# Routing the experts inside the masked cross attention, batch by batch

## The chip, the cores and the metric

The kernel runs on one core of a Trainium2 chip. Times are device microseconds of one execution, the median of several; lower is better. Four compute engines (TensorE, VectorE, ScalarE, GpSimd) and SyncE (SP), which starts most transfers, each run their own instructions in a fixed order and wait for each other by semaphores. An engine whose next instruction waits does nothing else meanwhile.

## What is computed

Five layers with residuals on x of 8 batches of 512 rows of 256 values: causal self attention, cross attention to a context of 64 rows per batch, a mixture of depths, self attention, and, last, cross attention with a mask and a mixture of 8 experts. Only the last two matter here:

```python
x = x + xattn(layernorm(x), ctx, ctx, mask, ...)        # 16 heads of 16
x = x + ffn(layernorm(x))

def ffn(x):                                             # U = 1024, E = 8, top 2
    logits = einsum('bsd,ed->bse', x, w_router)
    top_vals, top_idx = top_k(logits, 2)
    weights = softmax(top_vals)
    h = gelu(einsum('eud,bsd->bseu', w_up, x) + b_up)
    down = einsum('edu,bseu->bsed', w_down, h) + b_down
    return sum over the 2 chosen experts of weight * down
```

Only the chosen experts are computed: 8,192 (row, expert) pairs are sorted into tiles of 128 rows of one expert, at most 71 of them.

## The kernel before

The last stage is two functions, each with its own block of instructions per engine and a barrier behind it.

`cross_attention` (from L937) runs over 8 batches in a software pipeline. TensorE follows a list written out by hand (`order(b)`), whose steps are, for batch b of the main loop: `S` scores of a quarter of the heads (L1385, L1390), `M` the products for the row maxima of batch b+1 (L1373), `xt` the transposes of the normalised rows and `q` the query product of batch b+2, `PV` probabilities times values (L1401), `ot` the outputs turned back (L1344), `ob` the normalised outputs turned again (L1350), `e` the output product (L1358), and `v` the value rows of batch b+1 (L1335). ot1 is the step ot with index 1, M3 the fourth M, M(1,1) the second M of batch 1. S, M and PV have PSUM banks of their own. All others share `general`, two banks in turn: before each use TensorE waits until the use two places earlier in the list has been read (`bank_read(*uses[m - 2])`).

VectorE has its own order: `maxima` (adds the mask, L1231, and reduces, L1234), `normalise` of the outputs (L1242, L1246), `statistics` and `layer_norm` (L1206) of batch b+3, `add` of the residual (L1253), `valued`, `next_statistics` for the layer norm ahead of the experts. GpSimd makes `shift` (L1080, two halves per batch), the keys spread per head (L1071, `spread_keys`), the inverse deviations and the bias addition (L1090). ScalarE takes exponentials and copies from PSUM (`turned_back`, `copy_out`).

`mixture_of_experts` (from L2529) then normalises all rows (L2799), stores them to DRAM, and forms the router's logits batch by batch. One long chain of VectorE steps chooses the two best experts of all rows at once, ranks them by two products with 0/1 matrices, and gives each pair a place. A one-hot product on TensorE (L2975) builds the table of which row goes where. SP loads up and down weights (8 MB each) and stores x to the output meanwhile. Then 71 tiles run in a loop: GpSimd gathers 128 rows by an indirect transfer (L2711), TensorE turns them (L2986) and makes the up product (L2996), ScalarE the gelu, TensorE the down product (L3006), VectorE copies weights (L2906) and weighs the result, and GpSimd adds it into the output by an accumulating indirect transfer (L2720).

## Time and profile before

| | us |
|---|---|
| Median of 3 runs | 2469.56 (2465.19 to 2472.19) |
| Span of the profiled execution | 2460.5 |
| A middle batch of the masked cross attention | 27.76 |
| Last residual of batch 7 to the first expert product | 98.81 |
| 71 expert tiles, to the last product | 517.13 |

The profiled execution has no time of its own beside its span; the median is 9.1 us above the span, which is what lies around it. Times in rows are us from the span's start. A row of a timeline merges instructions of one kind that follow each other; "x8" is how many. A bracket at its end is the idle time of that engine ahead of it and what ended that.

### The profile page before, as it was taken

To read this page: it belongs to the slowest core of one execution; us is meant where nothing else is said; L and a number is where in the kernel's file an instruction comes from. 1 tells how busy PE (TensorE), PEld (TensorE's weight loads), DVE (VectorE), ACT (ScalarE), POOL (GpSimd) and SP (SyncE) were. 2 spreads that over 40 slices of the span, in tenths; PEclk is the share of its full clock that TensorE was granted. 3 is DMA by queue.
4 is the path that set the end of the run, shared out by engine and by line. 5 is a ranking of instruction groups with operands and counts; after the bars stand their busy time and mean duration, and the time that the engine had idled before them with its cause. 6 is when DMAs were issued, how large, how long until landed. Compare 5 with 4: busy or idle time off the path is not lost. (4 is left out here: it accounts for less than half of the span.)

```text
span 2460.5 us, 43406 instructions
## 1 busy us (share of the span) xinstructions
PE 2217.1 (90%) x13480; PEld 1390.6 (57%) x13481; DVE 1407.9 (57%) x3651; ACT 1184.3 (48%) x2803; POOL 823.4 (33%) x976
## 2 busy tenths in 40 slices
PE   7899998788986799899999999889985899999998
PEld 5344443354645566533333333345553799999997
DVE  4676776335864443577777777366655534343443
ACT  1666666523542563277777777523323433333332
POOL 3333333244432321333332321055431433333333
PEclk8999999899998899999999999999998999999999
DMA  6344434113220410323333333100009122222221
GB/s 163 105 134 130 137 126 129 48 48 129 90 80 34 114 42 1 97 82 99 105 104 95 104 100 100 56 10 10 9 19 381 51 34 36 34 36 34 36 34 23
DMA packets 160820, 196.94 MB, mean 80 GB/s; under 512 B 27238, under 2 KB 121104, under 8 KB 160528
## 3 DMA queue, kind: packets, MB, share of 16 engines
q1 hardware_dynamic: 145008, 175.47, 22.6%
q0 software_dynamic: 13680, 17.84, 4.4%
q10 hardware_dynamic: 1968, 1.60, 0.5%
q8 instruction: 84, 1.38, 0.2%
q14 instruction: 80, 0.66, 0.1%
HBM read 124.83 MB, written 70.12 MB: 79 GB/s over the span
## 5 line engine op out<-in xcount | busy, mean ns | idle before, releaser
L510 ACT ACTIVATE self_probs<-self_score_ps 128x512 f32<-128x512 f32 (+3 forms) x1024 | 472.3, 516 | 245.8 <-PE self_score_ps L878 240.9
L678 DVE TENSOR_REDUCE self_neg_max<-self_max_ps 128x1 f32<-128x512 f32 x512 | 328.2, 684 | 121.6 <-PE self_max_ps L867 117.8
L867 PE MATMUL self_max_ps<-self_k_stack,self_q_stack 96*128 96x512 bf16 (+3 forms) x1024 | 344.1, 343 | 42.1 <-DVE self_neg_max L675 30.6
L878 PE MATMUL self_score_ps<-self_q_stack,self_k_stack 99*128 99x512 bf16 (+3 forms) x1024 | 337.3, 344 | 14.6 <-ACT self_probs L510 13.3
L2784 ACT ACTIVATE x_stream<-experts_up_ps,experts_bias_now 128x128 f32<-128x128 f32 x568 | 161.9, 368 | 351.9 <-PE experts_up_ps L2996 351.9
L675 DVE CUSTOM_DVE_ANT_0 self_masked<-self_max_ps,self_later 128x256 f32<-128x256 f32 (+3 forms) x512 | 229.2, 487 | 120.8 <-PE self_max_ps L867 98.6
L2996 PEld LDWEIGHTS experts_up_ps<-experts_tileT,x_stream 128*128 128x128 f32 x2272 | 267.4, 194 | 5.2 <-issue 1.6
L2996 PE MATMUL experts_up_ps<-experts_tileT,x_stream 128*128 128x128 f32 x2272 | 267.8, 277 | 1.3 <-DVE x_stream L2906 1.3
L3006 PE MATMUL experts_down_ps<-experts_down,x_stream 128*128 x1136 | 256.8, 379 | 0.0
L893 PE MATMUL self_out_ps<-self_probs,self_values 128*32 128x512 f32 (+3 forms) x2048 | 234.3, 530 | 12.6 <-POOL self_probs L366 6.5
L878 PEld LDWEIGHTS self_score_ps<-self_q_stack,self_k_stack 99*128 99x128 bf16 x1024 | 98.2, 98 | 253.9 <-ACT self_probs L510 184.5
L3006 PEld LDWEIGHTS experts_down_ps<-experts_down,x_stream 128*128 128x128 f32 x1136 | 210.4, 190 | 25.7
L2720 POOL DMA_INDIRECT out_dram<-experts_result,experts_token_now x71 | 112.6, 1586 | 314.8 <-issue 278.3
L867 PEld LDWEIGHTS self_max_ps<-self_k_stack,self_q_stack 96*128 96x128 bf16 x1024 | 100.1, 98 | 191.8 <-DVE self_neg_max L675 71.7
L366 POOL TENSOR_SCALAR_AFFINE_SELECT self_probs<-self_probs 128x512 f32<-128x512 f32 x128 | 81.2, 635 | 215.3 <-ACT self_probs L510 215.3
L2904 DVE COPY experts_tileT<-experts_turn_ps 128x256 f32<-128x256 f32 x71 | 30.1, 424 | 190.0 <-PE experts_turn_ps L2986 190.0
L803 PE MATMUL self_general<-self_xnT,self_wqk 128*128 128x512 f32 x256 | 124.4, 612 | 1.7 <-ACT self_xnT L458 1.7
L2906 DVE COPY x_stream<-experts_up 128x2048 f32 x71 | 92.9, 1309 | 31.9 <-issue 31.9
L360 POOL TENSOR_TENSOR self_parts<-self_rest,self_parts 128x512 bf16<-128x512 f32 x64 | 74.4, 1165 | 104.5 <-ACT self_parts L486 104.5
L373 POOL CAST self_shift_parts<-self_neg_max 128x16 bf16<-128x16 f32 x64 | 15.7, 245 | 226.9 <-DVE self_neg_max L678 146.9
L893 PEld LDWEIGHTS self_out_ps<-self_probs,self_values 128*32 128x32 f32 x2048 | 40.7, 108 | 87.9 <-issue 53.7
L1080 POOL TENSOR_TENSOR crossx_shifts<-crossx_neg_max,crossx_mask_in 128x2048 f32<-128x2048 f32 x16 | 58.0, 3626 | 92.9 <-DVE crossx_neg_max L1234 92.9
(338 smaller groups left out, 3730.4 us busy)
## 6 DMA issues: line engine op xcount, KB each, us to landing
self_parts_dram<-self_parts SPq DMA_DIRECT2D x64, 384.0 KB, 2.7
self_q_stack<-self_parts_dram SPq DMA_DIRECT2D x384, 64.0 KB, 2.3
self_k_stack<-self_parts_dram SPq DMA_DIRECT2D x360, 64.0 KB, 2.3
self_out_dram<-self_o_raw SPq DMA_DIRECT2D x60, 256.0 KB, 2.1
crossx_out_dram<-crossx_o_raw SPq DMA_DIRECT2D x16, 512.0 KB, 2.7
experts_up<-moe_up_dram SPq DMA_DIRECT2D x8, 1024.0 KB, 9.2
experts_down<-moe_down_dram SPq DMA_DIRECT2D x8, 1024.0 KB, 10.5
self_o_now<-self_out_dram SPq DMA_DIRECT2D x30, 256.0 KB
```

The costliest lines, as they stand in the source:

```text
L510: act.activation(probs[:, GH * ((4 * n + j) % PROBS) + h, 0:w], score_ps[:, (16 * n + i) % 3, 0:w], ACT.Exp).then_inc(exp_done, 1)
L675: dve.tensor_tensor_reduce(masked[:, i % 2, 0:w], max_ps[:, i % 2, 0:w], later[:, S - w:S], -1.0, -NEG, ALU.add, ALU.min, neg_max[:, n % 2 ...
L678: dve.tensor_reduce(neg_max[:, n % 2, t, h:h + 1], max_ps[:, i % 2, 0:w], AX, ALU.max, negate=True).then_inc(max_read, 1)
L803: last = pe.matmul(general[:, bank("p", b, i)], wqk[:, k, COLUMNS[i]:COLUMNS[i] + P], xnT[:, k], start=(k == 0), stop=(k == KD - 1))
L867: last = pe.matmul(max_ps[:, i % 2, 0:w], q_stack[0:ROWS, h, P * t:P * t + P], k_stack[0:ROWS, h, 0:w], start=True, stop=True)
L878: last = pe.matmul(score_ps[:, m % 3, 0:w], k_stack[0:KROWS, head, P * j:P * j + P], q_stack[0:KROWS, head, S - w:S], start=True, stop=True)
L893: last = pe.matmul(out_ps[32 * h:32 * h + 32, S - w:S], values[:, b % 2, j, GH * g + h], probs[:, GH * ((4 * n + j) % PROBS) + h, 0:w], st ...
L2720: pool.indirect_dma_start(out=out.rearrange("b s d -> (b s) d"), out_offset=bass.IndirectOffsetOnAxis(ap=token_now[:, slot:slot + 1], axis=0),
L2784: act.activation(hidden[:, slot, u], up_ps[:, 2 * slot + u // 4, P * (u % 4):P * (u % 4) + P], ACT.Gelu, bias=bias_now[:, slot, u:u + 1]). ...
L2906: dve.tensor_copy(up_now[:, slot].rearrange("p k u -> p (k u)"), of(up, e)).then_inc(weights_copied, 1)
L2996: last = pe.matmul(up_ps[:, 2 * slot + u // 4, P * (u % 4):P * (u % 4) + P], up_now[:, slot, k, P * u:P * u + P], tileT[:, slot, k], start ...
L3006: last = pe.matmul(down_ps[:, slot, 0:D], hidden[:, slot, u], down[:, bass.ds(e, 1), D * u:D * u + D].rearrange("p o d -> p (o d)"), start ...
```

## The change

The routing moves into the cross attention. While batch b is in the main loop, batch b-2 is normalised, turned, multiplied by the router, and its choices are made, ranked and scattered to a table in DRAM; counts of the batches before are held for the ranks. Batches 6 and 7 are routed behind the loop. The table has a region of 4,096 entries per expert; an entry is (row read, row written, gate), preset to "nobody" for the second. In the tile loop each tile's 128 entries are loaded by SP, four tiles ahead. The up weights of experts 0 to 5 are loaded by SP inside the loop, the down weights by ScalarE's queue near its end, and up weights 6 and 7 when the experts start. Several buffers of the cross attention now lie in the space of the expert weights. Output and normalised rows are stored batch by batch.

TensorE's list, the new steps (nt: transposes of the rows, lg: logits, lt: logits turned, rk: ranks):

```diff
-            steps += [("ot", b - 1, 3)] * last + [("q", b + 2, 0)] * next2
+            steps += [("ot", b - 1, 3)] * last + [("q", b + 2, 0)] * next2 + [("nt", b - 2, 0)] * route
             steps += [("S", b, 2)]
-            steps += [("q", b + 2, 1)] * next2 + [("M", b + 1, 2)] * more + [("ob", b - 1, 1)] * last + [("PV", b, 0)]
-            steps += [("e", b - 1, 0)] * last
+            steps += [("nt", b - 2, 1)] * route + [("q", b + 2, 1)] * next2 + [("M", b + 1, 2)] * more + [("lg", b - 2, 0)] * route
+            steps += [("ob", b - 1, 1)] * last + [("PV", b, 0)]
+            steps += [("lt", b - 2, 0)] * route + [("e", b - 1, 0)] * last
             steps += [("S", b, 3)]
             steps += [("ot", b, 0)] + [("e", b - 1, 1)] * last + [("M", b + 1, 3)] * more
-            steps += [("ot", b, 1)] + [("v", b + 1, 0)] * more
+            steps += [("ot", b, 1)] + [("rk", b - 2, 0)] * route + [("v", b + 1, 0)] * more
...
-        closing += [("e", B - 1, 0), ("e", B - 1, 1)]
+        closing += [("e", B - 1, 0), ("e", B - 1, 1), ("nt", B - 2, 0), ("nt", B - 2, 1), ("lg", B - 2, 0), ("lt", B - 2, 0), ("rk", B - 2, 0)]
+        closing += [(what, B - 1, i) for what, i in (("nt", 0), ("nt", 1), ("lg", 0), ("lt", 0), ("rk", 0), ("tt", 0), ("ti", 0))]
```

VectorE's order (each step of the choices waits for the one before):

```diff
+                dve.wait_ge(r_ready, E + 12)
                 for b in range(B):
...
                         maxima(b + 1, 0)
+                    if route:
+                        rows_normalised(b - 2)
...
                         add(b - 1, 0)
+                    if route:
+                        choose_first(b - 2)
                     normalise(b, 0)
                     if b >= 1:
                         add(b - 1, 1)
                     if next3:
                         layer_norm(b + 3)
+                    if route:
+                        choose_second(b - 2)
                     if more:
                         maxima(b + 1, 3)
                     normalise(b, 1)
+                    if route:
+                        weigh_choices(b - 2)
+                        place_choices(b - 2)
...
                 normalise(B - 1, 3)
+                rows_normalised(B - 2)
                 add(B - 1, 0)
                 add(B - 1, 1)
                 next_statistics(B - 1)
+                choose_first(B - 2)
+                choose_second(B - 2)
+                rows_normalised(B - 1)
+                weigh_choices(B - 2)
+                place_choices(B - 2)
+                choose_first(B - 1)
+                choose_second(B - 1)
+                weigh_choices(B - 1)
+                place_choices(B - 1)
+                lay_out_tiles()
```

GpSimd (20 constants behind the second bias addition, then the loop):

```diff
                 add_bias(1)
+
+                pool.memset(vacant, 0.0).then_inc(r_ready, 1)
...
                 for b in range(B):
+                    if b >= 2:
+                        next_deviation(b - 2)
...
                         spread_keys(b + 3)
+                    if b == 3:
+                        pool.wait_ge(table_ready, 16)
+                    if b >= 3:
+                        scatter(b - 3)
                     if b + 1 < B:
                         shift(b + 1, 1)
-                    if b >= 2:
-                        next_deviation(b - 2)
                 next_deviation(B - 2)
+                scatter(B - 3)
                 next_deviation(B - 1)
-                pool.wait_ge(next_rstd, B)
+                scatter(B - 2)
+                scatter(B - 1)
...
+                def scatter(b):
+
+                    pool.wait_ge(routed, ROUTED * b + ROUTED)
+                    for k in range(2):
+                        for t in range(TT * b, TT * b + TT):
+                            pool.indirect_dma_start(out=ex.table, out_offset=bass.IndirectOffsetOnAxis(ap=ex.slot_of[:, k, t:t + 1], axis=0),
+                                                    in_=ex.entry[:, k, t], in_offset=None).then_inc(ex.scattered, 16)
```

ScalarE at the end of the loop, SP in the experts, and VectorE ahead of and in the tile loop:

```diff
+                act.wait_ge(score_full, SETS * B)
+                for e in range(6):
+                    act.dma_start(*ex.down_move(e)).then_inc(ex.weights_loaded, 16)
                 turned_back(B - 1, 0)
                 copy_out(B - 1, 1)
+                act.wait_ge(pv_full, 2 * B)
+                for e in range(6, E):
+                    act.dma_start(*ex.down_move(e)).then_inc(ex.weights_loaded, 16)
                 turned_back(B - 1, 1)
+                for b in (B - 2, B - 1):
+                    rows_copied(b, 0)
+                    rows_copied(b, 1)
+                    logits_kept(b)
+                    logits_turned(b)
+                    odds_taken(b)
...
+                sp.wait_ge(ex.scattered, 16 * 2 * B * TT)
+                for i in range(ENTRIES):
+                    bring_entries(i, i)
+                for e in range(6, E):
+                    sp.dma_start(*ex.up_move(e)).then_inc(last_loaded, 16)
...
+                for i in range(3):
+                    locate(i, i)
+                dve.wait_ge(ex.stored, 16 * B)
+                dve.wait_ge(ex.weights_loaded, 16 * (2 * E - 2))
+                dve.wait_ge(last_loaded, 32)
                 prepare(0, 0)
                 prepare(1, 1)
...
+                def tile(i, at):
+                    if not isinstance(i, int) or i + 2 < TILES:
+                        prepare(i + 2, at + 2)
+                    if not isinstance(i, int) or i + 3 < TILES:
+                        locate(i + 3, at + 3)
+                    weigh(i, at)
...
     with ExitStack() as ctx:
...
+        ex = Experts(nc, ctx, i["moe_router"], i["moe_up"], i["moe_bu"], i["moe_down"], i["moe_bd"], i["out"])
+        cross_attention(nc, c, "crossx1", *cross_weights("x1", i), i["ctx_t"], i["ctx_twice"], i["mask"], ex)
+        mixture_of_experts(nc, c, ex)
+        nc.clear_and_free_semaphores(ex.made)
+        nc.all_engine_barrier()
```

Six steps choose the first expert, nine the second (with counts), three make the gates and four the places, 22 in all. The old one-hot table, its products and the old routing chain are gone.

## Rows read from the trace of the kernel before

**Rows 1.** Windows: stretch, its us, each engine's busy us, TensorE clock, DMA share, GB/s.

```profile
1699.86:1727.62 27.76, 26.90 (x173) 16.16 (x172) 18.90 (x45) 9.79 (x12) 14.13 (x9) 1.00 0.04 11
1783.16:1805.38 22.22, 22.22 (x158) 13.92 (x156) 16.12 (x33) 7.23 (x8) 8.47 (x4) 1.00 0.00 1
1805.38:1834.96 29.58, 24.23 (x169) 15.29 (x167) 12.18 (x38) 9.34 (x11) 7.35 (x7) 1.00 0.00 1
1834.96:1933.77 98.81, 58.05 (x288) 37.35 (x289) 56.86 (x174) 38.15 (x93) 29.74 (x53) 0.82 0.76 269
1933.77:2450.90 517.13, 516.97 (x3546) 487.30 (x3546) 201.21 (x491) 168.84 (x638) 180.94 (x140) 0.99 0.21 34
```

**Rows 2.** TensorE's timeline, a batch's end: start, us, engine, line, [idle before <-releaser].

```profile
1723.38 1.89 PE L1358 MATMUL crossx_general<-crossx_wo,crossx_oT 128*128 128x256 f32 x8
...
1726.76 1.03 PE L1335 MATMUL crossx_general<-crossx_wv,crossx_ctx_one 128*128 128x256 f32 x4
1727.62 1.04 PE L1385 MATMUL crossx_score_ps<-ident,crossx_shifts 128*128 128x128 f32 x8
...
1730.58 0.63 PE L1350 MATMUL crossx_general<-ident,crossx_o_norm 128*128 128x128 f32 x4 [0.86 <-DVE crossx_o_norm L1246]
```

**Rows 3.** Timeline of VectorE over the same stretch.

```profile
1725.38 0.69 DVE L1253 TENSOR_TENSOR x_stream<-crossx_general,x_stream 128x512 f32<-128x512 f32 x1 [1.08 <-PE crossx_general L1358]
1725.99 1.37 DVE L1206 TENSOR_SCALAR crossx_xn<-x_stream,crossx_mean_var,crossx_rstd 128x256 f32<-128x256 f32 x4
1727.27 1.28 DVE L1231 TENSOR_TENSOR crossx_with_mask<-crossx_max_ps,crossx_mask_in 128x512 f32<-128x512 f32 x2
...
1730.01 0.42 DVE L1246 TENSOR_TENSOR crossx_o_norm<-crossx_general,crossx_r_sums 128x256 f32<-128x256 f32 x1
```

**Rows 4.** VectorE's timeline in the routing: two steps, one after the other.

```profile
1883.33 0.19 DVE L2827 TENSOR_TENSOR experts_gap<-experts_best 128x32 f32<-128x32 f32 x1
1883.55 0.42 DVE L2829 TENSOR_TENSOR experts_chosen<-experts_first,experts_second 128x256 f32<-128x256 f32 x1
```

**Rows 5.** Timeline of the masked stage's opening, three engines.

```profile
1626.55 1.29 DVE L1231 TENSOR_TENSOR crossx_with_mask<-crossx_max_ps,crossx_mask_in 128x512 f32<-128x512 f32 x2 [2.95 <-PE crossx_max_ps L1373]
...
1629.39 1.14 PE L1373 MATMUL crossx_max_ps<-crossx_k_blocks,crossx_q 64*128 64x256 f32 x8
...
1631.61 2.35 POOL L1090 TENSOR_TENSOR x_stream<-x_stream,crossx_out_bias 128x1024 f32<-128x1024 f32 x1
```

**Rows 6.** Timeline of GpSimd: the first and last of the routing's own constants.

```profile
1839.26 0.57 POOL L2682 MEMSET experts_count<- 128x32 f32 x8 [1.15 <-POOLq L1418]
...
1841.74 0.29 POOL L2693 TENSOR_SCALAR_AFFINE_SELECT experts_earlier<-experts_earlier 128x128 f32<-128x128 f32 x1
```

**Rows 7.** Timeline of GpSimd over the stretch of rows 2.

```profile
1729.89 3.62 POOL L1080 TENSOR_TENSOR crossx_shifts<-crossx_neg_max,crossx_mask_in 128x2048 f32<-128x2048 f32 x1 [4.70 <-DVE crossx_neg_max L1234]
```

**Rows 8.** Groups by line, GpSimd: count, busy us, mean ns, idle before.

```profile
L2711 POOL DMA_INDIRECT experts_tile_rows<-expert_rows_dram,experts_source_now x72 | 72.1, 1001 | 30.5 <-PE experts_turn_ps L2986 20.3 <-DVE experts_source_now L2888 8.7 <-issue 1.5
...
L2720 POOL DMA_INDIRECT out_dram<-experts_result,experts_token_now x71 | 112.6, 1586 | 314.8 <-issue 278.3 <-DVE experts_result L2917 21.2 <-DVE experts_source_now L2888 13.3
```

**Rows 9.** Timelines of the queues that start transfers: SP's, and ScalarE's in stage 1.

```profile
1895.16 2.63 SPq L2676 DMA_DIRECT2D experts_down<-moe_down_dram  x1
...
31.35 2.77 ACTq L570 DMA_DIRECT2D self_k_stack<-self_parts_dram  x6
```

**Rows 10.** Timeline of the front of the expert tiles and of the last batch.

```profile
1824.00 0.63 PE L1350 MATMUL crossx_general<-ident,crossx_o_norm 128*128 128x128 f32 x4 [1.13 <-DVE crossx_o_norm L1246]
...
1927.46 1.25 POOL L2711 DMA_INDIRECT experts_tile_rows<-expert_rows_dram,experts_source_now  x1 [3.24 <-DVE experts_source_now L2888]
...
1933.77 2.47 PE L2996 MATMUL experts_up_ps<-experts_tileT,x_stream 128*128 128x128 f32 x10 [1.26 <-DVE x_stream L2906]
```

**Rows 11.** Timeline of VectorE beside GpSimd in the opening.

```profile
1611.52 6.15 DVE L1206 TENSOR_SCALAR crossx_xn<-x_stream,crossx_mean_var,crossx_rstd 128x256 f32<-128x256 f32 x4
```

**Rows 12.** Groups by line, the page: the copy ahead of each expert tile.

```profile
L2906 DVE COPY x_stream<-experts_up 128x2048 f32 x71 | 92.9, 1309 | 31.9 <-issue 31.9
```

More of the change, by code:

```diff
@@ L1046, in _, with load @@
                 sp.dma_start(out_bias[:], bias_o).then_inc(rest_loaded, 16)
-                for b in range(B):
+                sp.dma_start(router, ex.w_router.rearrange("(k p) e -> p k e", p=P)).then_inc(router_loaded, 16)
+                def load(b):
                     wait(sp, v_full, b - 1)
```

668 lines of the change are left out of this document (349 added, 319 removed).

## The prediction

> **What bounds the kernel now.** I read the last stage only; nothing ahead of it changes. First its windows, for who is busy where [rows 1]: a middle batch of the masked cross attention takes 27.76 us with TensorE busy 26.90 (batches 2 to 5 all show 27.8), batch 6 takes 22.22 with TensorE busy 22.22, batch 7 to its last residual 29.58. TensorE bounds this part; VectorE is busy 18.90 of 27.76. Then comes a front of 98.81 us until the first expert product, with 269 GB/s moving: normalising, routing, the one-hot table and all weight loads. The 71 expert tiles take 517.13 us with TensorE busy 516.97, and nothing of that product is changed. So the change can win in the front alone, and can lose in the batches.
>
> Second, the timelines of a batch's end, because new work is put there. The reader is to see the one idle of the batch, 0.86 us ahead of ob: ob waits for a VectorE chain that starts when product e,1 ends (1725.27) and runs add, layer norm, maxima 3, normalise 1, to 1730.43 [rows 2, 3]. That chain is 5.16 us long, and TensorE covers most of it with M3, ot1, v and S0.
>
> **The change part by part**, as differences to the profiled execution (span 2460.5 us; the runs' median lies 9.1 us above, and I add the sum to the median).
>
> Work per routed batch. TensorE: 8 transposes at the price of those in S0 (8 in 1.04) [rows 2], so 0.9; logits, 16 passes of 128 columns, 0.5 if the four column groups overlap fully and 1.7 if not at all, I take 1.4, since the passes of one group follow each other; one transpose 0.1; five small rank products 0.3. VectorE: four row normalisations 1.37 like L1206 [rows 3], and 22 steps that wait for each other. Two such steps start 0.22 apart [rows 4], so 4.8. VectorE would be busy 25 of 27.8, which still fits; the order is what costs.
>
> The general bank has two halves, and each use waits until the use two places before was read. In the old order v (the value rows of the next batch) came two places after e,1. Now rk stands between, so v comes two places after ot1 and waits for normalise 1, the end of the VectorE chain. In that chain nine steps of choose_second are put ahead of maxima 3: 9 x 0.22 = 2.0, chain 7.2. And v (0.86, from 1726.76 to 1727.62) and S0 (ob would be free to start 2.1 later) no longer lie beside the chain but behind it: 3.0. Together ob comes 5.0 later. Ahead of it TensorE has its own 0.9 + 1.4 + 0.1, and nt0 waits 1.0 for normalise 3 of the batch before, which old q1 met two products later. Sum 8.4 per batch. Choose_first costs nothing: it stands in the 1.1 to 1.8 us that VectorE idles before add and normalise 0 (the 1.08 in rows 3). With that cover gone it would cost its 1.3. Batches 2, 3, 4: 25.2. Batches 5 and 6, walked the same way, have no layer norm (and 6 no queries or transposes of a later batch to lie beside the waits): 7.9 and 9.9. Batch 7 to ob: 5.5. Total 48.5. Bounds per batch: 6.5 (logits at 0.5 and shorter steps) and 9.5.
>
> Opening. VectorE now waits, before maxima of batch 1, for all constants that GpSimd makes, and GpSimd begins them after its second bias addition, at 1631.61 + 2.35 [rows 5]. The routing's old constants took 2.77 us from 1839.26 to 1842.03 [rows 6]; without two of them and with two larger memsets I take 4.0 (3 to 5). VectorE gets on at 1637.9 in place of 1626.55. M(1,1) waits for its first half, at 1639.2 in place of 1629.39: +9.8 (8.8 to 10.8). Nothing covers it, as TensorE is the bound and its order is fixed; behind it queue q, S and all the rest.
>
> GpSimd. Eight scatters per batch stand between spreading the keys and the second shift, in the place where GpSimd idles 4.70 before a shift of 3.62 [rows 7]. The trace has no plain scatter: a gather takes 1.00 us and an accumulating one 1.59 [rows 8], with 0.3 between. I take 1.3 apiece, like the gather, for it adds nothing and checks no bound; both ends 1.1 and 1.9. Eight are 10.4. In the longer batch (36.1) the keys are spread 8.4 ahead of the next S0, so the scatters end 2.0 and the shift 5.6 after it; S2, which needs the shift, comes 13 after. So nothing in the batch, but rows_normalised waits for GpSimd's next deviation at 6.9, just when VectorE is ready. At 1.9 apiece two batches lose 4.4 each and the end 9.6, together 18; at 1.1 the end gains 3.
>
> SP's loads and stores lie beside TensorE's work: 11 GB/s there now [rows 1]. The loads that ScalarE starts do not. A 1 MB load of 1 KB rows held SP's sequencer 2.63 us once its queue was full; six small loads took ScalarE's 2.77 [rows 9], 0.46 each. Six down loads follow the last exponential; the first two find an empty queue, four wait: about 12 us, in which turned_back and copy_out of batch 7 stand behind them, two more loads ahead of the last turned_back. From ob at 1824.00 [rows 10] to the last residual it was 10.96; I get 11 more (2 if the queue takes all eight, 14 at most). TensorE idles 12 us there. The old front, idle in places, shows a granted clock of 0.82 [rows 1], between the levels of 1.2 and 2.4 GHz; at the lower one the two last output products (1.89 each [rows 2]) cost as much again, and I add 4 (0 to 6).
>
> Front. After the last residual, batches 6 and 7 are routed one after the other: 9.9 to the choices placed for batch 6 and 17.9 for batch 7. GpSimd scatters 6, then 7: 9.9 + 10.4 + 10.4 = 30.7, the barrier 1.15 [rows 6]. Then the last scatter's landing, entry loads, and gather to first product (6.31 from 1927.46 to 1933.77 [rows 10]) make about 42. Two up loads at 2.63 each stand behind the entry loads; with their landing and the copy they end at 46. So 46 in place of 98.8: -52.8 (-58 to -47). One more clearing and barrier at the end: +1.
>
> Expert tiles: an entry load and one cast per tile replace three small copies; with TensorE at 516.97 of 517.13 that is hidden, worth nothing either way.
>
> Sum: 48.5 + 9.8 + 11 + 4 - 52.8 + 1 = +21.5, so **2491 us**.
>
> **The rivals.** A, faster: VectorE's chain doesn't bind and each routed batch costs only TensorE's own 2.7 us. For it: VectorE idles 9 us of every batch. Against it: the idle lies elsewhere than at the batch's end. Six batches 16, opening 9.8, front -52.8, ScalarE 2, end 1: -24, so 2446. It turns to faster where a routed batch costs under 4.6 us.
>
> B, a lock between VectorE and GpSimd. Four tensor_scalars took 6.15 us beside two GpSimd instructions [rows 11], against 1.37 [rows 3]. If layer norm or the choices meet scatters in the same manner, batches 3 to 6 pay 4.8 each: +19, so 2510. The Trainium skill (SBUF — State Buffer, Who interferes with whom) says that of the two engines the first to start holds the shared ports for its whole instruction; by that rule the scatters' descriptors would hold VectorE too, and the 6.15 agrees with the rule for GpSimd's compute.
>
> C, the tile loop: the lookup of the next rows now stands behind the weights copy of 1.31 us [rows 12], so the gather starts later and shares GpSimd with the accumulation. Should a tile lose 1 us, 71 lose 71: 2562. Against it: the gather has most of a 7.3 us tile.
>
> D, the change doesn't shorten the front as meant: 13 MB still move after batch 7, 34 us at 2.63 per MB. If they come behind the routing and not beside it, the front is 60 and the time 2505.
>
> **How the numbers follow.** Forecast 0.62, its own range 2470 to 2512: batches -10 to +6, ScalarE and clock -13 to +5, scatters -3 to +18, not all at once. A 0.17, B 0.10, C 0.05, D 0.06. 0.3% (7.4 us) is about what a measurement can tell from no change. Faster is A alone, 0.17; within 0.3% is the lower edge of the forecast, 0.13; slower 0.70. The range 2456 to 2526 takes in the forecast, B, D and the upper edge of A.
>
> **What would show it.** Right: middle batches of 35 to 37 us, with TensorE's longest idle ahead of v (L1335), released by o_norm; M(1,1) some 10 us late; ScalarE's transfers of 2.6 us between its last exponential and o_raw; a front near 46 that ends on scatters and up loads. Wrong: middle batches under 32 (A), layer norms of several us beside scatters (B), tiles over 7.4 us (C), or a scatter far from 1.3.

## The result, and the profile after

The changed kernel takes 2508.82 us (median of 4, 2506.31 to 2515.08) where the kernel before took 2467.38 in the same session: a ratio of 1.0169 [1.0148, 1.0190], 41 us slower. The forecast was 2491, 21.5 us slower, in a range from 2456 to 2526.

The profiled execution of the changed kernel has a span of 2508.2, 47.7 above the one of before. That execution took 2509.93, 1.7 more than its span, and other executions of the kernel before take 1.7 to 1.8 more than theirs. So the 9.1 of "Time and profile before" does not lie around the span: the profiled execution of the kernel before took 5 to 7 us less than the medians, which is why the profiles differ by 47.7 and the medians by 41. Cut at the same events in both traces, the stages are (us):

| stage | before | after | difference | predicted |
|---|---|---|---|---|
| all ahead of the first M product of the masked stage | 1605.23 | 1608.97 | +3.7 | 0 |
| opening: first M product to first scores of batch 1 | 38.15 | 48.83 | +10.7 | +9.8 |
| batches 1 to 6, and batch 7 to its ob | 180.62 | 237.23 | +56.6 | +48.5 |
| ob of batch 7 to its last residual | 10.96 | 23.21 | +12.2 | +15 |
| front: last residual to first up product | 98.81 | 51.96 | -46.9 | -52.8 |
| 71 tiles, to the end of the last down product | 516.97 | 527.99 | +11.0 | 0 |
| what follows | | | +0.2 | +1 |
| sum | | | +47.7 | +21.5 |

Where no edit reaches, the first row goes from 1605 to 1618 in the profiles of this case, so experiments below are read stage by stage, and by their ratios.

Windows of the changed kernel, with the columns of [rows 1]: a middle batch, ob of batch 7 to its last residual, the front, the tiles.

```profile
1686.25:1723.40 37.15, 30.01 (x202) 18.16 (x201) 27.59 (x69) 11.46 (x17) 16.57 (x10) 0.97 0.22 65
...
1895.03:1918.24 23.21, 11.80 (x52) 7.88 (x52) 6.83 (x24) 2.44 (x4) 9.05 (x10) 0.63 1.06 358
1918.24:1970.20 51.96, 14.18 (x95) 11.05 (x96) 16.05 (x73) 4.71 (x11) 19.62 (x21) 0.57 0.28 102
1970.20:2498.20 528.00, 523.97 (x3546) 487.33 (x3546) 177.20 (x348) 170.85 (x639) 177.45 (x138) 1.00 0.21 33
```

**A batch.** 37.15 stands against 27.76 in [rows 1]: TensorE is busy 3.1 longer and idle 7.14 in place of 0.86. The view of waits names all of that idle (engine, tile and line that waited, whom for; us, times, longest):

```profile
PE crossx_general L1587 <- DVE crossx_o_norm L1386: 2.9, 1, 2.9
PE crossx_general L1680 <- DVE crossx_held L1448: 2.4, 1, 2.4
PE crossx_general L1660 <- DVE crossx_o_norm L1386: 1.0, 1, 1.0
PE crossx_general L1602 <- DVE crossx_o_norm L1386: 0.9, 1, 0.9
```

L1587 is v, L1680 rk, L1660 nt, L1602 ob, which alone waited before. TensorE's timeline of the same stretch, columns as in [rows 2]:

```profile
1715.33 0.66 PE L1596 MATMUL crossx_general<-ident,crossx_o_raw 128*128 128x128 f32 x4
1718.43 0.18 PE L1680 MATMUL crossx_general<-crossx_chosen,crossx_earlier 128*128 128x32 bf16 x1 [2.45 <-DVE crossx_held L1448]
...
1721.54 2.08 PE L1587 MATMUL crossx_general<-crossx_wv,crossx_ctx_one 128*128 128x256 f32 x4 [2.86 <-DVE crossx_o_norm L1386]
1723.40 1.91 PE L1637 MATMUL crossx_score_ps<-ident,experts_down 128*128 128x128 f32 x8
```

And VectorE, which TensorE waits for:

```profile
1716.33 0.18 DVE L1428 TENSOR_REDUCE experts_up<-experts_up 128x4 f32<-128x32 f32 x1
...
1718.11 0.17 DVE L1448 CAST crossx_held<-experts_up 128x8 bf16<-128x8 f32 x1
1718.32 1.29 DVE L1371 TENSOR_TENSOR experts_up<-crossx_max_ps,crossx_mask_in 128x512 f32<-128x512 f32 x2
...
1721.40 3.19 DVE L1456 TENSOR_SCALAR experts_up<-experts_up 128x4 f32<-128x4 f32 x1
```

The reader is to see the chain of the forecast: choose_second runs 1716.33 to 1718.28, rk waits for its last step, and v waits for normalise 1 behind maxima 3. Two things are new. After the two idles v takes 2.08 and the scores 1.91, where [rows 2] have 1.03 and 1.04: TensorE's granted clock has gone to its lower level, 0.50 where it was 1.00 (window below, columns of [rows 1]). And the 3.19 us of a step on four numbers per row are rival B's lock: it ends at 1724.59, and a shift of GpSimd (3.62 us from 1720.94) at 1724.56.

```profile
1720.90:1731.10 10.20, 9.56 (x32) 6.04 (x32) 7.73 (x21) 1.62 (x2) 4.88 (x3) 0.50 0.56 159
```

Batch 3 of this profile is long, 40.23 us, where the six profiles below that keep TensorE's list as it is have 37.2 to 37.9. It is the clock again: it was granted 0.50 for the first 7.7 us of that batch, in e4 for 1.3. So of the 56.6 in the table 3 are this profile's own; e4 and e9 have 53.6.

**Behind the batches**, ScalarE's timeline (ACTq is its queue of transfers):

```profile
1893.73 11.88 ACTq L1316 DMA_DIRECT2D experts_down<-moe_down_dram  x6
1905.72 0.60 ACT L1248 ACTIVATE crossx_oT<-crossx_general 128x512 f32<-128x512 f32 x1 [11.79 <-issue]
```

and GpSimd's, with the first and the last of the 16 scatters in the front:

```profile
1927.89 1.09 POOL L1156 DMA_INDIRECT expert_table_dram<-experts_entry,experts_slot_of  x1 [6.49 <-DVE experts_slot_of L1468]
1929.29 0.96 POOL L1156 DMA_INDIRECT expert_table_dram<-experts_entry,experts_slot_of  x1 [0.30 <-issue]
...
1946.96 0.96 POOL L1156 DMA_INDIRECT expert_table_dram<-experts_entry,experts_slot_of  x1 [0.31 <-issue]
```

TensorE passes the barrier and meets the first up product:

```profile
1954.35 6.43 PE L60 MATMUL experts_down_ps<-ident 128*128 128x128 f32 x32 [14.82 <-PEq L1712]
...
1970.20 1.20 PE L3055 MATMUL experts_up_ps<-experts_tileT,x_stream 128*128 128x128 f32 x4 [2.85 <-DVE x_stream L3000]
```

The last scatter ends at 1947.92, 29.7 behind the last residual at 1918.24, but the barrier opens only 6.4 later, where [rows 6] show 1.15. The products of L60 are a warm-up and delay nothing: the next product waits 2.61 behind them for gathered rows.

### The profile page after: what moved, and what is told of

It reads as the page before. It is cut to its first block and busy times, and to the rows that moved or that the text cites. A ratio compares the mean times of both kernels' runs of the same rounds, so it can differ in the third digit from the quotient of the medians.

```text
span 2508.2 us, 43276 instructions
## 1 busy us (share of the span) xinstructions
PE 2219.8 (89%) x13470; PEld 1389.5 (55%) x13471; DVE 1385.8 (55%) x3569; ACT 1164.3 (46%) x2752; POOL 860.0 (34%) x1010
## 5 line engine op out<-in xcount | busy, mean ns | idle before, releaser
L893 PE MATMUL self_out_ps<-self_probs,self_values 128*32 128x512 f32 (+3 forms) x2048 | 233.9, 529 | 12.2 <-POOL self_probs L366 6.1
L2925 POOL DMA_INDIRECT experts_tile_rows<-expert_rows_dram,experts_ids_now x71 | 69.4, 978 | 266.3 <-DVE experts_ids_now L2990 253.5
L2934 POOL DMA_INDIRECT out_dram<-experts_result,experts_ids_now x71 | 112.5, 1584 | 105.5 <-issue 84.3
L3000 DVE COPY x_stream<-experts_up 128x2048 f32 x71 | 87.1, 1227 | 38.8 <-issue 38.8
```

The source lines that it names most:

```text
L893: last = pe.matmul(out_ps[32 * h:32 * h + 32, S - w:S], values[:, b % 2, j, GH * g + h], probs[:, GH * ((4 * n + j) % PROBS) + h, 0:w], st ...
L2934: pool.indirect_dma_start(out=out.rearrange("b s d -> (b s) d"), out_offset=bass.IndirectOffsetOnAxis(ap=ids_now[:, at % ENTRIES, 1:2], ax ...
L3000: dve.tensor_copy(up_now[:, slot].rearrange("p k u -> p (k u)"), of(up, e)).then_inc(weights_copied, 1)
```

## The experiments

Theory after this result: the waits of rk and v cost the batches most, and the clock behind them the rest; the opening is VectorE's wait for the constants; ScalarE's hold is its six loads; the front hangs on the scatters; and TensorE's own register read lengthens the tiles. The rivals: the lock (B) in the batches, the gather (C) or SP's entry loads in the tiles. Each run takes the changed kernel and edits one of these unless it says otherwise. "Stage" means a row of the table above.

**The order of the choices (e1, e6).** Second choice and ranks are moved a batch later, so that neither chain stands ahead of maxima 3 and rk no longer ahead of v:

```diff
 # e1, TensorE
-            steps += [("nt", b - 2, 1)] * route + [("q", b + 2, 1)] * next2 + [("M", b + 1, 2)] * more + [("lg", b - 2, 0)] * route
+            steps += [("nt", b - 2, 1)] * route + [("q", b + 2, 1)] * next2 + [("rk", b - 3, 0)] * rank + [("M", b + 1, 2)] * more + [("lg", b - 2, 0)] * route
...
-            steps += [("ot", b, 1)] + [("rk", b - 2, 0)] * route + [("v", b + 1, 0)] * more
+            steps += [("ot", b, 1)] + [("v", b + 1, 0)] * more
 # e1, VectorE, ahead of maxima(b + 1, 2); the old places are empty
+                    if b >= 3:
+                        choose_second(b - 3)
+                        weigh_choices(b - 3)
+                        place_choices(b - 3)
```

> Edit to the changed kernel: the second choice, the gates and the places of a batch run one batch later, in the time VectorE idles ahead of maxima 2, and the rank products stand behind q1 there, no longer between ot1 and v; GpSimd's eight scatters of a batch are split four ahead of spreading the keys and four behind. Theory (the batch's end waits for VectorE's chain through choose_second): the waits ahead of the ranks (2.4 to 2.8 us) and of v (2.8 us) go, and with them the half clock behind them; batches 2 to 5, now 37.2, 40.2, 37.2, 35.9, come to 30 to 31.5, batch 6 from 33.3 to 25 or 26, batch 7 to ob from 25.0 to 22 or 23; total 32 to 40 us less, ratio about 1.003. Rival (VectorE itself is the bound in a routed batch, busy 24 to 28 us of it): the wait only moves to another product, batches stay at 33 to 35, 15 us less, ratio about 1.011.

Measured: 1.0122 [1.0099, 1.0146]; the batches sum to 215.24, 22.0 less (18.9 against e4 and e9), and a middle batch takes 34.1: well short of the 32 to 40 expected, and in the rival's range. Two steps on VectorE stood still (e1's timelines of VectorE and of GpSimd):

```profile
1767.35 1.43 DVE L1432 TENSOR_TENSOR experts_up<-experts_up 128x32 f32<-128x32 f32 x1
1768.82 0.19 DVE L1433 SCALAR_TENSOR_TENSOR experts_up<-experts_up 128x32 f32<-128x32 f32 x1
...
1769.49 0.19 DVE L1445 TENSOR_TENSOR crossx_chosen<-experts_up 128x32 bf16<-128x32 f32 x1
...
1770.15 2.24 DVE L1453 TENSOR_TENSOR crossx_held<-crossx_held,experts_up 128x8 bf16<-128x8 bf16 x1
```

```profile
1765.12 3.62 POOL L1143 TENSOR_TENSOR experts_down<-crossx_neg_max,crossx_mask_in 128x2048 f32<-128x2048 f32 x1 [5.62 <-DVE crossx_neg_max L1377]
...
1769.02 1.04 POOL L1126 TENSOR_TENSOR crossx_rstd<-crossx_var_eps,minus_half 128x4 f32<-128x4 f32 x1
1770.03 2.34 POOL L1161 TENSOR_TENSOR x_stream<-x_stream,crossx_out_bias 128x1024 f32<-128x1024 f32 x1
```

The first ends at 1768.78 with the shift (1768.74), the second at 1772.39 with the bias addition (1772.37), and rk then waits 1.93 for it. So the lock is real, and in this order it lies on the path. The reduction just ahead of the held step took 0.15. The Trainium skill (SBUF — State Buffer, Who interferes with whom) states that a reduction never contends with GpSimd, and that a VectorE instruction with two SBUF inputs does when GpSimd reads SBUF; the rows of the shift and of the bias addition agree. The row between them does not: beside GpSimd's 1.04 us on four numbers per row, three such steps took their usual 0.16 to 0.19 (L1445 is one). So not every instruction of GpSimd that reads SBUF holds VectorE for its length.

e1 also moved work behind the loop: the odds of batch 5 then stand ahead of ScalarE's loads, and ob to last residual is 7.6 longer than in the changed kernel (30.79). e6 moves the chain to where GpSimd only issues scatters, and the scatters into the two gaps between its computations:

```diff
 # e6, TensorE, ahead of the last scores
+            steps += [("lt", b - 2, 0)] * route + [("e", b - 1, 0)] * last + [("rk", b - 3, 0)] * rank
 # e6, VectorE, behind maxima(b + 1, 2), and behind add(b - 1, 0)
+                    if b >= 3:
+                        choose_second(b - 3)
...
+                    if b >= 3:
+                        weigh_choices(b - 3)
+                        place_choices(b - 3)
 # e6, GpSimd
+                    if b >= 4:
+                        scatter(b - 4, (0,))
                     if b + 1 < B:
                         shift(b + 1, 0)
...
+                    if b >= 4:
+                        scatter(b - 4, (1,))
                     if b + 3 < B:
                         spread_keys(b + 3)
```

> Edit: as in e1, the second choice, gates and places run one batch later, but behind maxima 2, where GpSimd has no arithmetic to do, with the ranks ahead of S3; the scatters of a batch come a batch later, four ahead of the first shift, four behind the bias addition. Theory (in e1 the remaining 3.7 us of batches 3 to 5 are VectorE steps of 0.2 us that stood still for 1.4 and 2.2 us beside GpSimd's shift and bias addition, and the lower clock behind that wait): every step is 0.2 us again, batches 3 to 5 come from 34.1 to 30.5 to 31.5, batch 6 to 26 or 27, batch 7 to ob 22 to 23.5; from the first S of batch 1 to the last ob 201 us (215 in e1, 237 in the changed kernel). ScalarE's loads stand behind the odds as in e1, so ob to residual stays near 30. Total 25 to 32 us less, ratio about 1.005. Rival (VectorE's sum of work binds): 212 to 218 as in e1.

Measured: 1.0103 [1.0081, 1.0126]; batches 205.44, 31.8 less than in the changed kernel, 28.7 less than in e4 and e9 (e7, with the same order, has 204.00). In the loop the moved steps are back at 0.16 to 0.22, beside scatters. So 28.7 of the 53.6 are the place of the second choice, gates and places and of rk, with the clock that fell behind their waits; 24.8 remain for the work itself and its waits. The ratio shows some 16 us, not the 25 to 32 expected: the profiled execution is the fastest of six (2484.97, median 2494.22).

**The clock (e5).** Dummy products fill the idles ahead of rk and v in batches 2 to 6; nothing else moves.

```diff
+                for b in range(2, B - 1):
+                    idle["rk", b - 2, 0] = (out_ps[:, 0], 9 if b < 5 else 4)
+                    idle["v", b + 1, 0] = (out_ps[:, 0], 11)
```

> Edit to the changed kernel: TensorE is kept busy in its two waits of a routed batch, with 9 (4 from batch 5 on) dummy products of 0.235 us ahead of the ranks and 11 ahead of v; no order is changed. Theory (the granted clock falls to its lower level behind these two idle stretches, v 2.07 us in place of 1.03, the first scores 1.9 in place of 1.04): v and the scores run at 1.03 and 1.04 again, batches 2 to 6 are 1.5 to 2.5 us shorter each (after: 37.2, 40.2, 37.2, 35.9, 33.3), 8 to 12 us less, ratio about 1.013. Rival (the lower clock has another cause, or the products at the lower clock lie beside VectorE's chain anyway): nothing, ratio 1.017.

Measured: 1.0156 [1.0126, 1.0187]; batches 227.45, 9.8 less than in the changed kernel and 6.7 less than the 234.2 of e4 and e9. The granted clock is 1.00 from batch 1 to the ob of batch 7. TensorE's timeline in e5:

```profile
1719.83 2.17 PE L60 MATMUL crossx_out_ps<-ident 128*128 128x128 f32 x18
...
1722.54 2.70 PE L60 MATMUL crossx_out_ps<-ident 128*128 128x128 f32 x22
1725.55 1.13 PE L1587 MATMUL crossx_general<-crossx_wv,crossx_ctx_one 128*128 128x256 f32 x4 [0.31 <-DVE crossx_o_norm L1386]
1726.52 1.04 PE L1637 MATMUL crossx_score_ps<-ident,experts_down 128*128 128x128 f32 x8
```

v is back at 1.13 and the scores at 1.04, so the doubling came from the idles. Part of the gain goes into a new wait: ob now stands 0.67 for L1463, a step behind the one that the lock holds. The interval overlaps that of the changed kernel, so it is the rows, not the ratio, that show it.

**The opening (e2).** VectorE's wait moves to the first use of the constants:

```diff
-                dve.wait_ge(r_ready, E + 12)
...
+                    if b == 2:
+                        dve.wait_ge(r_ready, E + 12)
```

> Edit: VectorE's wait for GpSimd's constants moved from ahead of the batch loop to ahead of its first choice in batch 2. Theory: M(1,1) waits 7.3 us for that; the opening from M(0,0) to the first S of batch 1, 48.8 us now and 38.2 in the kernel before, falls back to 38 to 40; 9 to 11 us less, ratio about 1.013. Rival (the constants also hold GpSimd's shift of batch 1, so the wait only moves to the scores): 0 to 4 us less, ratio about 1.016.

Measured: 1.0163 [1.0138, 1.0187], not to be told from the changed kernel. The opening is 9.2 shorter (39.65), but batch 1 takes 32.60 for 28.45. In the changed kernel M(1,1) stood 7.34 us for VectorE's L1371; here part of that comes back in the batch. GpSimd makes the constants from 1637.44 to 1640.40 and its next shift starts 3 us late, so its bias addition (1645.30, 2.36) and key spreading (from 1647.61) meet the layer norm, which takes 3.52 in place of 2.09. VectorE in e2:

```profile
1646.74 3.52 DVE L1346 TENSOR_SCALAR experts_down<-x_stream,crossx_mean_var,crossx_rstd 128x256 f32<-128x256 f32 x4
```

and TensorE behind it, first idle and then at the lower clock (granted 0.50 from 1652.6):

```profile
1653.48 1.09 PE L1603 MATMUL crossx_general<-ident,crossx_o_norm 128*128 128x128 f32 x4 [2.97 <-DVE crossx_o_norm L1386]
1654.50 2.08 PE L1626 MATMUL crossx_max_ps<-experts_down 64*128 64x256 f32 x8
```

**The down loads (e3).** The eight loads go from ScalarE's queue to SP's, between its stores of batches 6 and 7.

```diff
-                for e in range(6):
-                    act.dma_start(*ex.down_move(e)).then_inc(ex.weights_loaded, 16)
...
+                        for e in range(6):
+                            sp.dma_start(*ex.down_move(e)).then_inc(ex.weights_loaded, 16)
```

> Edit: the eight loads of the down weights are started by SP, six once the last scores are done and two behind the store of batch 6, and ScalarE starts none. Theory (ScalarE is held 11.9 us by the six loads, with the copies of the last batch behind): from ob of batch 7 to the last residual 23.2 us now becomes 11 to 13; 10 to 12 us less, ratio about 1.0125. Rival (the front ends on transfers anyway, so what comes earlier waits for them there): the front grows by as much, 0 to 2 us less.

Measured: 1.0146 [1.0122, 1.0169]; ob to last residual 12.25, 11.0 less. The front is 2.5 longer, as SP's stores of the normalised rows now stand behind the loads and VectorE waits 2.20 for one of them.

**The tiles (e4, e8, e9).** In the changed kernel a tile has a mean of 7.42 us where the first five, ahead of the loop, have 7.25. e4 reads the register that names a tile's expert on TensorE ahead of the up products of the next tile, not behind them:

```diff
+                    e = expert_at(pe, i)
...
-                    output(i, at)
+                    output(i, at, e)
```

> Edit: TensorE reads the expert's number of a tile into its register ahead of the tile's up products, no longer between the turns and the down products. Theory (the tile loop, 528.0 us against 517.0 in the kernel before, loses 0.1 to 0.9 us ahead of the down products of a tile because that read comes late): the loop returns to 517 to 519; 9 to 11 us less, ratio about 1.0125. Rival (TensorE waits there for VectorE's weighed result of two tiles before, or for fetched instructions): no change, ratio 1.017, pitch of the tiles still 7.25 to 8.1.

Measured: 1.0135 [1.0113, 1.0158]; tiles 519.41, 8.6 less. Groups of TensorE's weight loads over the tiles (busy us, mean ns, idle before), first the changed kernel, then e4:

```profile
L3066 PEld LDWEIGHTS experts_down_ps<-experts_down,x_stream 128*128 128x128 f32 x1136 | 210.2, 190 | 36.0 <-issue 8.9
```

```profile
L3067 PEld LDWEIGHTS experts_down_ps<-experts_down,x_stream 128*128 128x128 f32 x1136 | 210.4, 190 | 26.2
```

The kernel before has 25.7 in this place, so 10.3 of the 11.0 us are idle ahead of the down product's weights, and e4 takes 9.8 of it away. This holds beyond two profiles: the nine other runs with the late read have 528.2 to 535.3 for the tiles, the three with the read ahead 517.9 to 519.4. Why the same read, which stood there before, comes later now, two more runs ask. e8 takes SP's entry loads out of the loop (all 71 ahead of it), e9 gives TensorE a loop body of two tiles in place of four.

```diff
 # e8
-        entry_now = sb("entry_now", [P, ENTRIES, 3])
+        entry_now = sb("entry_now", [P, TILES, 3])
 # e9, TensorE alone
-                tile_loop(pe, tile)
+                with pe.Fori(1, (TILES - 3) // 2) as j:
+                    for i in range(1, 3):
+                        tile(2 * j + i, i)
```

> Edit: all 71 entry loads, each with SP's register read, are made ahead of the first tile, which waits for them, so SP does nothing in the tile loop; TensorE's register read stays where it was. The front grows by 55 to 75 us, which is no finding. Theory (SP's register read and load per tile delay TensorE's own register read): the tile loop comes back to 517 to 520 us and the pitch to 7.25. Rival (the delay lies in TensorE's program, four tiles to a loop body in place of two): 526 to 531 us.

> Edit to the changed kernel: TensorE's program alone loops over two tiles to a body again, as in the kernel before, in place of four; its register read stays behind the turns, and the other engines keep four. Theory (the read comes late by the loop body of four: the five tiles ahead of the loop have a pitch of 7.25, those in it 7.34 to 8.8, with SP's loads and without them alike): the pitch is 7.24 to 7.25 throughout, the loop 517 to 519 us against 528 to 530, ratio about 1.0125. Rival (the read itself is slower than in the kernel before, from a tile of another place and shape): 526 to 530, ratio 1.017.

Measured: tiles 530.35 in e8 (one execution, 2585.44 us in all, since the loads ahead make the front 126.60) and 529.44 in e9 (1.0180 [1.0157, 1.0202]). Neither is the cause.

**The front (e10).** The scatters of batches 6 and 7 are left out, so their pairs reach no expert; all else runs.

```diff
-                scatter(B - 2)
-                scatter(B - 1)
```

> Leaves out the scatters of batches 6 and 7, so their tokens get no expert. Of the front's 52 us, 20.2 are these 16 scatters, with 8.0 of them behind VectorE's last step, and 6.4 lie between the last scatter and the first instruction behind the barrier, where the kernel before shows 1.15. Theory (the barrier waits for the scatters' landing): the front falls by 8.0 and by about 5 more, to 38 to 40 us. Rival (the longer barrier is from clearing the semaphores): 43 to 45.

Measured: front 38.40, 13.6 less (one execution, 2507.49 us in all, as its tiles took 535.33). TensorE's last routing product ends at 1942.60 and the barrier opens 1.57 later:

```profile
1941.94 0.66 PE L1694 MATMUL crossx_general<-ident,experts_up 128*128 128x128 f32 x2 [3.45 <-DVE experts_up L1487]
1944.17 6.28 PE L60 MATMUL experts_down_ps<-ident 128*128 128x128 f32 x32 [1.57 <-PEq L1710]
```

So the scatters hold the front twice: in the changed kernel they end 29.7 behind the last residual, where e10's last product ends 21.0 behind it, and the barrier behind them takes 6.4 in place of 1.57, 4.9 more. That is the 13.6. The rival (clearing the semaphores) would have given 43 to 45. In eleven profiles with the change, all but e10's and e12's, the first product behind the barrier starts 6.42 us behind the end of the last scatter, to 0.01 us.

**All together (e7, e11, e12).** e7 is e6 with e3 and e4, with the constants made where GpSimd idles ahead of its first shift and VectorE's wait as in e2, and with SP's up loads ahead of the entry loads:

```diff
 # e7 on top of e6, e3, e4
-                shift(0, 0)
...
                 pool.memset(vacant, 0.0).then_inc(r_ready, 1)
...
+                shift(0, 0)
```

> All edits together: the order of e6, the loads on SP of e3, the register read of e4, the constants made in GpSimd's idle ahead of the first shift with VectorE's wait at its first choice, and the two late up loads ahead of the entry loads. Theory (the terms are separate and add): opening 38 to 40 us, batches to the last ob 201, ob to residual 12 to 13, front 48 to 50, tiles 519; 60 to 68 us less than the changed kernel, ratio 0.989 to 0.993, faster than the kernel before by 17 to 27 us. Rival (what comes earlier waits for transfers and scatters in the front): front 60 and more, ratio 0.995 to 1.0.

Measured: 0.9942 [0.9922, 0.9963], faster than the kernel before (2456.28 against 2471.47), by a little less than expected. Opening 38.24, as before the change; batches 204.00; ob to last residual 16.05; tiles 518.19. The front stayed at 51.69: the two up loads land earlier, but the four entry loads behind them take 5.2 us (median) to land and not 1.8. VectorE's timeline in e7, a chain beside scatters up to the key spreading, then GpSimd's:

```profile
1768.50 0.19 DVE L1435 TENSOR_TENSOR experts_up<-experts_up 128x32 f32<-128x32 f32 x1
...
1770.06 0.17 DVE L1456 TENSOR_TENSOR crossx_held<-crossx_held,experts_up 128x8 bf16<-128x8 bf16 x1
...
1772.86 1.03 DVE L1436 SCALAR_TENSOR_TENSOR experts_up<-experts_up 128x32 f32<-128x32 f32 x1
```

```profile
1769.35 0.96 POOL L1164 DMA_INDIRECT expert_table_dram<-experts_entry,experts_slot_of  x1 [0.30 <-issue]
...
1772.79 2.07 POOL L1142 TENSOR_TENSOR experts_down<-crossx_k_all,head_ones 128x512 f32<-128x512 f32 x2 [1.22 <-PE crossx_score_ps L1652]
```

Steps with two inputs that run beside scatters take 0.17 and 0.19; one beside the key spreading takes 1.03 (it belongs to the first choice, which meets the key spreading in two batches of e6 and e7). Scatters do hold steps of another kind, casts and tensor_scalars, but briefly. In the front of the changed kernel, GpSimd and VectorE:

```profile
1935.61 0.96 POOL L1156 DMA_INDIRECT expert_table_dram<-experts_entry,experts_slot_of  x1 [0.30 <-issue]
```

```profile
1936.15 0.39 DVE L1468 CAST experts_slot_of<-experts_up 128x8 uint32<-128x8 f32 x1
```

That cast takes 0.17 elsewhere, and here ends with the scatter. The tensor_scalar of the gates goes from 0.16 to 0.40 in the same way (e7, 1860.85); no step with two inputs took more than 0.07 us over its usual time beside a scatter in any profile.

e11 adds dummy products in the short idles, moves batch 5's routing behind the last normalise, and issues the up loads from ScalarE:

```diff
 # e11 on top of e7
-        closing = [("ob", B - 1, 0), ("PV", B - 1, 1), ("rk", B - 3, 0), ("ot", B - 1, 2), ("ot", B - 1, 3), ("ob", B - 1, 1)]
+        closing = [("ob", B - 1, 0), ("PV", B - 1, 1), ("ot", B - 1, 2), ("ot", B - 1, 3), ("ob", B - 1, 1), ("rk", B - 3, 0)]
...
-                    sp.dma_start(*ex.up_move(e)).then_inc(last_loaded, 16)
+                    act.dma_start(*ex.up_move(e)).then_inc(last_loaded, 16)
```

> As e7, and: the last routed ranks and choices of batch 5 behind ob and the last normalisations of batch 7; ScalarE's odds of batch 5 behind its copies; dummy products ahead of ob, of the rows' transposes and of three products of the last batch, where TensorE waits about a microsecond; the two late up loads started by ScalarE, so that the entry loads no longer queue behind them on SP. Theory (what e7 left are these waits, the lower clock behind them, and entries landing 6.6 us after their issue): batches to the last ob 201 to 203 us (204.0 in e7), ob to residual 11.5 to 13 (16.05), front 47 to 49 (51.7), tiles 518 to 519; 8 to 11 us less than e7, ratio 0.989 to 0.991. Rival (the scatters of batches 6 and 7 bound the front, whatever lands sooner): front 51 as before, ratio 0.992 to 0.994.

Measured: 0.9934 [0.9916, 0.9952], 2454.57 against 2468.41, where 0.989 to 0.991 was expected; ob to last residual 12.25, but the front 58.63. SP's queue in e11 shows why, and VectorE behind it:

```profile
1854.05 13.32 SPq L1117 DMA_DIRECT2D experts_down<-moe_down_dram  x6
...
1871.18 2.84 SPq L1103 DMA_DIRECT2D expert_rows_dram<-crossx_ctx_all  x1
```

```profile
1883.72 1.38 DVE L1416 TENSOR_SCALAR crossx_ctx_all<-x_stream,experts_mean_var,experts_rstd 128x256 f32<-128x256 f32 x4 [6.89 <-DMA expert_rows_dram<-crossx_ctx_all]
```

The store of batch 6's rows stands behind six loads of 1 MB, and normalising batch 7, which writes the same buffer, waits 6.89 for it. e12 puts the down loads behind all stores; it also goes back to the late register read, but from a tile of its own.

```diff
 # e12 on top of e11, SP, behind the last store
+                for e in range(E):
+                    sp.dma_start(*ex.down_move(e)).then_inc(ex.weights_loaded, 16)
...
-            return cell_of(eng, 0, i, E - 1)
+            cell = ex.expert_of[0:1, i:i + 1] if isinstance(i, int) else ex.expert_of[0:1, bass.ds(i, 1)]
```

> As e11, with two differences in two stages. SP starts all eight down loads behind the last store: in e11 the rows of batch 6 were stored behind six loads, and VectorE's rows of batch 7, which go into the same buffer, waited 6.9 us for that store. And the experts' numbers of the tiles are in a tile of their own, one value each, as in the kernel before, with TensorE's read behind the turns again. Theory on the front: it falls from 58.6 to 50 to 52 us. Theory on the tiles (the read is slower from the tile that also holds the tables' rows): 517 to 519 us; rival (it is slower for what the other engines read at the same time): 526 to 531, as after. Ratio 0.990 to 0.992 with the first, 0.994 to 0.996 with the rival.

Measured: 0.9991 [0.9978, 1.0005], not to be told from the kernel before; front 56.39, not 50 to 52, and tiles 532.97. The tiles are 15.0 longer than in e11, so where the register is read from is not the cause, and reading it ahead is worth its whole gain. The front gained little: the scatters end sooner, 31.0 behind the last residual (at 1898.21) in place of 36.7, but now 8 MB of loads move beside them and the barrier opens 10.4 later. That the loads are the reason is likely, not shown. GpSimd's last scatter in e12, and TensorE behind the barrier:

```profile
1897.25 0.96 POOL L1158 DMA_INDIRECT expert_table_dram<-experts_entry,experts_slot_of  x1 [0.30 <-issue]
```

```profile
1908.61 5.67 PE L60 MATMUL experts_down_ps<-ident 128*128 128x128 f32 x32 [18.80 <-PEq L1722]
```

## Why the prediction was right and wrong

**Batches, 48.5 predicted, 56.6 measured.** The waits are where the forecast put them, for the reason it gave: nt 0.97 (1.0 predicted), steps 0.22 apart, rk for choose_second, v for normalise 1; e6 shows that the order, with the clock behind its waits, makes 28.7 of the 53.6 in e4 and e9. Logits were taken at 1.4 and took 0.66 (16 passes in 0.66 at 1709.83 in e5, where the clock is full): the lower bound was nearer. The missing term is the clock. The forecast allowed for the lower level behind ScalarE's loads, where it expected an idle of 12 us, but not behind idles of 2.4 to 2.9 in each batch; e5 gives 0.8 to 2.5 back in each of batches 2 to 6 and loses 0.9 in batch 7, 6.7 in all. 3 more are the long stay at the lower level in batch 3 of this profile. With the clock full, e5 has 46.8 for the whole, so 48.5 was a good sum for all but this term.

**Rival B** (a lock, 2510) has the nearest time, and its mechanism exists, but not its place: in the changed kernel it holds L1456, with gates and places behind it, and TensorE waits for other steps. The time that it would have explained is explained by the clock, the front and the tiles, so its nearness is luck. What holds VectorE for microseconds is GpSimd's arithmetic, not its scatters. The prediction's reading of the Trainium skill (SBUF — State Buffer, Who interferes with whom), by which the scatters would hold VectorE too, is right for casts and tensor_scalars, at 0.24 us at most, and refuted for steps with two inputs by the 0.17 to 0.19 of e7. The layer norms took 1.4 to 1.5 beside scatters, not the 6.15 on which B was priced.

**Opening, +9.8, measured +10.7.** The mechanism was right: e7, with the constants early, gives the whole of it back. But two errors hide in the near total. The constants took 2.96 (1637.62 to 1640.58), not 4.0, and M(1,1) came 8.8 later, not 9.8; behind its 7.34 of idle, M(1,1) and the query product then ran 1.9 longer at the lower clock (2.08 for 1.14, 2.89 for 1.98), a term put at nothing. That late constants would cost again when only the wait is moved (e2) was not foreseen.

**Scatters** were taken at 1.3 apiece and take 0.96 and 0.30 between, 1.26; no time in a batch, as forecast.

**ScalarE's loads, +11 and 4 for the clock; measured +12.2 in all.** Six loads held it 11.9 (12 predicted). Both terms were a little large: the outputs turned back (1907.37) start 9.4 later behind ob than before, and from there to the last residual it is 2.8 longer, at the lower clock (the output products took 5.36 for 3.69). e3 gives 11.0 of it back.

**Front, 46 predicted, 51.96 measured.** The scatters ended 29.7 behind the last residual (30.7 predicted). The step that failed is the barrier, taken at 1.15 from [rows 6], where no scatter was under way: it took 6.4, and e10 shows 1.57 without scatters. The remaining 15.9 to the first up product were taken at 14.2.

**Tiles, 0 predicted, +11.0 measured.** This is the largest miss beside the batches. "That is hidden, worth nothing either way" asked whether VectorE and the transfers fit beside TensorE, and they do; it did not ask what TensorE itself issues between two products. The idle is 0.15 us a tile ahead of the down product, and e4 takes most of it away. Rival C's mechanism, the gather, is not it: the products that turn a gathered tile waited 0.5 us in all 71. Its sign, tiles over 7.4 us, came true (7.42) for another reason. What made the read late stays open; e8, e9 and e12 exclude SP's loads, the length of the loop body and the tile that is read.

**A**, faster, turned on a routed batch under 4.6 us. It was 9.4, and in e6 batches 3 to 5 still took 3.8 to 5.7 more than before; e11, with the short idles filled, has 4.0 to 4.1 there and is faster. **D** asked for a front of 60: it was 52, since most of the weights landed ahead of the last residual, at 358 GB/s in that window.

Together: batches +8.1, tiles +11.0, front +6.0, opening +0.9, less 2.8 behind ob and 0.8 at the end, and 3.7 of the stages ahead, which differ from profile to profile: 26.2, the difference of 47.7 to 21.5. By the medians the change cost 41 us, about twice the 21.5 forecast: the direction and the places were right, the size was half, and the time lies inside a range that is 70 us wide.

What stays open beside the register: what in the barrier waits for the scatters. They land 2.1 us (median) behind their issue, less than 6.4; e10 shows that without them it is short, and the constant 6.42 that it hangs on the end of the last one. Other work between the last scatter and the barrier, or fewer and larger scatters, was not tried.

## What to carry to other kernels

Work that fits into an engine's idle share is not free where each of its steps stands ahead of something that another engine waits for: place it by what is queued behind it, and by what the neighbouring engine does then. The same change came out 1.7% slower and, with its steps, its loads and its register read elsewhere, 0.6 to 0.7% faster. Idles of 2 to 3 us on TensorE cost more than their length here, and what is issued between two products of a loop, a register read too, can count once per round.

## What the runs showed of the hardware

- After idles of 2.45 and 2.86 us, with 0.25 us of products between, TensorE ran at the lower level (granted 0.50): 2.08 for 1.03, 1.91 for 1.04. With the idles filled, 1.13 and 1.04. The length of one idle does not decide it: after 1.40 us in e6 a product took 2.08 for 1.13 (1750.62), after 1.54 us in batch 1 of the changed kernel the clock stayed at 1.00.
- A VectorE step on 128x4 numbers took 3.19 us, others 1.03 to 2.24 for 0.17 to 0.19, each ending with an arithmetic instruction of GpSimd on 512 to 2048 numbers per row. Beside one of 1.04 us on four numbers per row, two-input steps took 0.16 to 0.19. Beside scatters two-input steps took 0.17 to 0.19, a cast 0.39 for 0.17, a tensor_scalar 0.40 for 0.16.
- The barrier opened 6.42 us behind the last scatter in eleven profiles, 10.4 in one with 8 MB of loads beside the scatters; without scatters under way 1.57 behind the last product.
- Entry loads of 1.5 KB behind two loads of 1 MB landed after 5.2 us (median), and after 1.8 without; with the large ones in another engine's queue (e11) after 6.0.
